# First period of a conditioned residual kernel rearranged: load order, staging, grouped matmuls, norms of the next tiles

## The edit

The change touches only the work of the first group. The loads are issued in another order, and several of them are staged in other buffers (two x tiles, b2 and the table rows in `ug`, the t and s tables in `tmp_b`, the affine matrix in the third gather buffer), so that two parts of the first layer's weight are loaded without waiting. GpSimd does the four reciprocal roots of x before the gathers, and the third gather waits for the styles. The norms of tiles 0 and 1 come later in VectorE's list, the styles and the first MLP matmuls earlier. The second MLP layer and batch_rows are issued chunk by chunk round the three quads, and batch_rows keeps three sums in three quads that are added by a product with three stacked identities (`fold`). Norms of tiles 4 and 5, the weight sum and the row sums of w2 move in VectorE's list; the sum of the x part is now kept in `ug`. The core of the diff:

```diff
-        stage_hi, stage_lo = early_hi["l1"], raw_w["l1"]
-        row_raw = stage_hi[:, 0, 0:3 * C * QUAD]
-        x_stage = {2: stage_hi[:, 1, :], 3: stage_hi[:, 2, :]}
-        b2_in = stage_hi[:, 3, :]
-        tab_raw = {"t": stage_lo[0:TROWS, 0, :], "s": stage_lo[0:TROWS, 1, :]}
-        aff_raw = stage_lo[:, 2:4, :]
         wm_in, wn_in, wr_in, wsum = early_hi["l1"], raw_w["l1"], raw_w["x"], ug
+        x_stage = {2: ug[:, 0, :], 3: ug[:, 1, :]}
+        b2_in, row_raw = ug[:, 2, :], ug[:, 3, 0:3 * C * QUAD]
+        tab_raw = {"t": tmp["b"][0:TROWS, 0, :], "s": tmp["b"][0:TROWS, 1, :]}
+        aff_raw = gb[:, 2, :, :]
...
+        fold = mx[0:TROWS, 3, :]
...
-            put("ids", pw_ids[:], idx_pw)
-            put("ids", k_ids[:], idx_k)
             load_xt(0)
-            put("aw", soft[:, 0, :], aw.rearrange("(a k) -> a k", a=1).to_broadcast([P, 6]))
-            put("mx", mx, mlp_x)
-            put("cols", cols[:], cols_in)
-            put("cmp", cmp[:], sel_cmp)
             put("ident", ident[:], eye)
             load_xt(1)
             put("x2", x_stage[2], x[2 * P:3 * P, :])
             put("x3", x_stage[3], x[3 * P:4 * P, :])
             load_sel(0)
+            put("cmp", cmp[:], sel_cmp)
+            put("ids", pw_ids[:], idx_pw)
+            put("ids", k_ids[:], idx_k)
+            put("aw", soft[:, 0, :], aw.rearrange("(a k) -> a k", a=1).to_broadcast([P, 6]))
             put("tab_t", tab_raw["t"], tab_src[0])
             put("tab_s", tab_raw["s"], tab_src[1])
             put("w_t", raw_w["t"], w1_part(1))
             for c in range(C):
                 load_xT(0, c)
+            put("mx", mx, mlp_x)
+            put("aff", aff_raw, square(affine_t))
+            put("cols", cols[:], cols_in)
             put("w_s", raw_w["s"], w1_part(5))
-            put("row", row_raw, row_src)
-            put("b2", b2_in, b2_row.rearrange("(a d) -> a d", a=1).to_broadcast([P, D]))
             put("w1", w1_in[0:32, 3, :], res_w1)
             put("w1", w1_in[0:64, 2, :], noi_w1)
             put("w1", w1_in[:, 0:2, :], square(mem_w1))
+            put("mrows", mrows, mlp_rows)
+            put("row", row_raw, row_src)
             put("w_h", raw_w["h"], w1_part(0))
-            put("mrows", mrows, mlp_rows)
             for m in range(3):
                 put(f"m{m}", m_in[m], square(mlp_w2[m]))
-            put("aff", aff_raw, square(affine_t))
+            put("b2", b2_in, b2_row.rearrange("(a d) -> a d", a=1).to_broadcast([P, D]))
+            put("w_m", wm_in, w1_part(2))
+            put("w_n", wn_in, w1_part(3))
+            load_xt(4)
+            load_xt(5)
             sp.wait_ge(mlp1_mm, 1)
             put("w_r", wr_in, w1_part(4))
-            load_xt(4)
-            load_xt(5)
-            sp.wait_ge(row_lo_done, 1)
-            sp.wait_ge(b2_ready, 1)
-            sp.wait_ge(a1_done, 4)
-            put("w_m", wm_in, w1_part(2))
-            for n in "ts":
-                sp.wait_ge(tab_ready[n], 1)
-            sp.wait_ge(style_ready, 1)
-            put("w_n", wn_in, w1_part(3))
-            sp.wait_ge(mlp2_mm, 2)
+            sp.wait_ge(mlp2_mm, 1)
             put("w_w2", raw_w["w2"], square(int_w2))
             sp.wait_ge(wn_added, 1)
-            sp.wait_ge(batch_mm["n"], 1)
+            sp.wait_ge(batch_mm, 1)
             put("w_l1", raw_w["l1"], square(weight_t))
...
+                if t == 2:
+                    pool.wait_ge(style_ready, 1)
...
+            rstd_x(0)
+            rstd_x(1)
+            rstd_x(2)
+            rstd_x(3)
+            pool.wait_ge(ld["ids"], 32)
             gather_gb(0)
             gather_gc(0)
             gather_gb(1)
-            rstd_x(0)
-            rstd_x(1)
-            gather_gb(2)
-            rstd_x(2)
-            rstd_x(3)
             rstd_a(0)
             gather_gc(1)
+            gather_gb(2)
             rstd_a(1)
             gather_gc(2)
             rstd_a(2)
...
+            split_rows(0)
             for n in "ts":
                 act.wait_ge(ld[f"tab_{n}"], 16)
                 nc.scalar.activation(tab[n][:], tab_raw[n], ACT.Copy).then_inc(tab_hi[n], 1)
-            split_rows(0)
             act.wait_ge(aw_ready, 1)
             act.wait_ge(ld["w_t"], 16)
             high("t", raw_w["t"], wsm[:, 1:2])
             split_t(0, 0)
             split_t(0, 1)
-            gate(0)
-            gate(1)
+            split_t(0, 2)
 
             for i in range(GROUPS):
                 n, more = i + 1, i + 1 < GROUPS
                 if i:
                     u_out(i - 1, 3)
-                split_t(i, 2)
                 if i:
+                    split_t(i, 2)
                     split_sum(i - 1)
                 split_t(i, 3)
                 if not i:
+                    gate(0)
                     act.wait_ge(ld["w_s"], 16)
                     high("s", raw_w["s"], wsm[:, 5:6])
                 split_s(i, 0)
                 split_s(i, 1)
+                if not i:
+                    gate(1)
...
+                    act.wait_ge(mlp1_add, 1)
+                    nc.scalar.activation(mh, mh, ACT.Silu).then_inc(mlp_act, 1)
+                    act.wait_ge(ld["w_h"], 16)
+                    high("h", raw_w["h"], wsm[:, 0:1])
                     gate(2)
                 split_h(i, 1)
                 split_s(i, 3)
                 split_h(i, 2)
-                if not i:
-                    act.wait_ge(ld["w_h"], 16)
-                    high("h", raw_w["h"], wsm[:, 0:1])
-                    act.wait_ge(mlp1_add, 1)
-                    nc.scalar.activation(mh, mh, ACT.Silu).then_inc(mlp_act, 1)
                 gate(i * TPG + 3)
                 split_h(i, 3)
                 if i:
@@ -545,21 +544,23 @@
                     split_x(i, c)
                 if not i:
                     act.wait_ge(ld["w_m"], 16)
+                    act.wait_ge(a1_done, TPG)
+                    act.wait_ge(b2_ready, 1)
+                    act.wait_ge(row_lo_done, 1)
                     nc.scalar.activation(wsum[:], wm_in, ACT.Copy, scale=wsm[:, 2:3]).then_inc(wm_scaled, 1)
                     act.wait_ge(wx_sum, 1)
-                    act.wait_ge(mlp2_mm, 3)
-                    high("x", raw_w["x"], 1.0)
-                    act.wait_ge(batch_mm["n"], 1)
-                    nc.scalar.activation(mh[0:QUAD, :], uy[0:QUAD, 0, :], ACT.Copy).then_inc(batch_copied, 1)
+                    act.wait_ge(mlp2_mm, 1)
+                    high("x", wsum[:], 1.0)
+                    gate(n * TPG)
+                    act.wait_ge(batch_mm, 1)
+                    nc.scalar.activation(mh, uy[0:TROWS, 0, :], ACT.Copy).then_inc(batch_copied, 1)
                     act.wait_ge(w2_mean, 1)
                     for c in range(C):
                         nc.scalar.activation(w_hi["w2"][:, c, :], raw_w["w2"][:, c, :], ACT.Identity, bias=ssum[:, c:c + 1]).then_inc(hi_done["w2"], 1)
-                    act.wait_ge(ld["w_l1"], 16)
-                    nc.scalar.activation(squares, raw_w["l1"], ACT.Square).then_inc(l1_sq, 1)
...
                 add_be(i, 3)
                 if not i:
+                    act.wait_ge(ld["w_l1"], 16)
+                    nc.scalar.activation(squares, raw_w["l1"], ACT.Square).then_inc(l1_sq, 1)
                     filled(act, "dcoef")
                     high("l1", raw_w["l1"], 1.0)
...
+            pick_rows(0)
+            low_rows(0)
             for n in "ts":
                 dve.wait_ge(tab_hi[n], 1)
                 q = slice(QUAD, 2 * QUAD)
                 nc.vector.tensor_tensor(tab[n][q, :], tab_raw[n][q, :], tab[n][q, :].bitcast(F32), ALU.subtract).then_inc(tab_ready[n], 1)
-            dve.wait_ge(ld["cmp"], 16)
-            pick_rows(0)
-            low_rows(0)
-            first_norm(0)
-            second_norm(0)
             make_t(0, 0)
             make_t(0, 1)
             low("t", wsm[:, 1:2])
             low_t(0, 0)
             make_t(0, 2)
             low_t(0, 1)
-            first_norm(1)
-            second_norm(1)
+            first_norm(0)
 
             for i in range(GROUPS):
                 n, more = i + 1, i + 1 < GROUPS
                 f = n * TPG
-                low_t(i, 2)
                 if i:
+                    low_t(i, 2)
                     add_square(i - 1, 3)
                 make_t(i, 3)
+                if not i:
+                    low_t(i, 2)
+                    second_norm(0)
                 make_s(i, 0)
                 if i:
                     low_sum(i - 1)
                 low_t(i, 3)
                 if not i:
                     low("s", wsm[:, 5:6])
+                    bank = filled(dve, "styles")
+                    dve.wait_ge(ld["cols"], 16)
+                    nc.vector.scalar_tensor_tensor(out=style[:], in0=bank[:, 0:C * BATCH].rearrange("p (c b) -> p c b", c=C), scalar=GAIN,
+                                                   in1=cols[:, COL_AFFB, :].unsqueeze(2).to_broadcast([P, C, BATCH]),
```

(138 more changed lines are left out.)

## What the kernel has to compute

```python
# x: (8, 1024, 512) float32; 8192 tokens of 512 features
def block0(x, ...):
    h = ln(x, pw_g[pathway], pw_b[pathway])        # gathered rows of a 500-row table
    h = ln(h, cp_g[kind], cp_b[kind])              # 5 rows
    t = ln(x, tm_g[kind], tm_b[kind])              # 5 rows
    m = x + mlp_ln(cond_512, mem_*)[:, None]       # one row per batch element
    n = x + mlp_ln(cond_64, noi_*)[:, None]
    r = x + mlp_ln(fside, res_*)[:, None]
    s = ln(x, ms_g[scale], ms_b[scale])            # 3 rows
    w = softmax(aw)
    cat = concat([w[0]*h, w[1]*t, w[2]*m, w[3]*n, w[4]*r, w[5]*s])
    return mlp_ln(cat, int_*)                      # 3072 -> 512 silu 512 -> 512, then ln
def mlp_ln(s, W1, b1, W2, b2, g, b):
    return ln(silu(s @ W1 + b1) @ W2 + b2, g, b)
def block1(x, w, weight, ...):                     # modulated linear layer
    styles = w @ (affine_w / 16).T + affine_b
    y = (x * styles) @ weight.T * rsqrt(sum((weight * styles)**2))
    return clip(y + bias, -256, 256)
x = x + block0(x, ...)
out = x + block1(x, cond_512, ...)
```

## The kernel as it stood

| | |
|---|---|
| median of 3 runs | 1284.67 us (1284.22 to 1287.51) |
| profiled execution, own time | 1286.94 us |
| its span | 1285.1 us |
| TensorE matmul busy | 1223.4 us (95%) |
| VectorE busy | 945.4 us (74%) |
| ScalarE busy | 542.3 us (42%) |
| GpSimd busy | 212.3 us (17%) |
| mean granted TensorE clock | 0.984 of full |

### One profiled run, no edit

How to read it: one execution, slowest core, us unless ns; L and a number is a source line. 1 busy time by engine, 2 the same in 40 slices (tenths; PEclk the granted TensorE clock), 3 DMA queues, 4 the chain that set the end, 5 groups by cost and what they waited for, 6 DMA issues and landing times.

```text
span 1285.1 us, 15260 instructions
## 1 busy us (share of the span) xinstructions
PE 1223.4 (95%) x5304; PEld 958.1 (75%) x5304; DVE 945.4 (74%) x1752; ACT 542.3 (42%) x836; POOL 212.3 (17%) x262
## 2 busy tenths in 40 slices
PE   3797799999999999999999999999999999999996
PEld 2464587887878787787878788787878878787884
DVE  6627588796868778786868878686877878687736
ACT  2312534436353433535353443635344353535352
POOL 3101021120202121020112112021212102011000
PEclk9999799999999999999999999999999999999998
DMA  9632123141322324132232314122231413222001
GB/s 301 210 139 98 38 91 113 33 140 56 99 80 91 113 69 128 31 123 69 87 105 91 108 38 139 56 93 86 90 113 57 138 34 118 65 89 97 26 1 66
DMA packets 51932, 119.44 MB, mean 93 GB/s; under 512 B 6416, under 2 KB 6800, under 8 KB 51760
## 3 DMA queue, kind: packets, MB, share of 16 engines
q1 hardware_dynamic: 37520, 68.12, 16.5%
q0 software_dynamic: 14336, 50.34, 12.2%
HBM read 101.66 MB, written 16.78 MB: 92 GB/s over the span
## 4 chain that ended last, share of the span: by engine, by line
PE 49%; DVE 28%; issue 9%; ACT 6%; DMA 5%; POOL 2%; SPq 0%; DVEq 0%; POOLq 0%; ACTq 0%
PE pre L1029 10%; PE pre L1033 9%; PE pre L1036 9%; DMA gc<-cp_table,k_ids 4%; PE uy L1078 3%; PE uy L1079 3%; PE uy L1081 3%; DVE ug L750 3%; DVE lo_b L707 3%; DVE lo_a L757 3%; PE turn L1008 3%; ACT tmp_c L453 2%; PE turn L992 2%; DVE raw L623 2%; DVE gb L646 2%
## 5 line engine op out<-in xcount | busy, mean ns | idle before, releaser
L425 ACT ACTIVATE gb<-gb,ra 128x512 f32<-128x512 f32 x64 | 46.3, 724 | 222.1 <-DVE gb L659 208.7
L357 POOL DMA_INDIRECT gb<-pw_table,pw_ids x64 | 67.1, 1049 | 393.2 <-PE turn L992 377.7
L1078 PE MATMUL uy<-hi_c,w_hi_w 128*128 128x512 f32 x256 | 106.7, 417 | 2.9 <-ACT hi_c L455 2.3
L1081 PE MATMUL uy<-lo_c,w_hi_w 128*128 128x512 f32 x256 | 106.3, 415 | 0.1
L1091 PE MATMUL uy<-hi_a,w_hi_l 128*128 128x512 f32 x256 | 101.2, 395 | 4.7 <-ACT hi_a L483 4.7
L1094 PE MATMUL uy<-lo_a,w_hi_l 128*128 128x512 f32 x256 | 101.5, 396 | 0.7 <-DVE lo_a L757 0.7
L1092 PE MATMUL uy<-hi_a,w_lo_l 128*128 128x512 f32 x256 | 101.0, 395 | 0.0
L1079 PE MATMUL uy<-hi_c,w_lo_w 128*128 128x512 f32 x256 | 100.6, 393 | 0.0
L1061 PE MATMUL pre<-lo_b,w_hi_x 128*128 128x512 f32 x256 | 99.6, 389 | 0.0
L1059 PE MATMUL pre<-hi_b,w_hi_x 128*128 128x512 f32 x256 | 99.6, 389 | 0.0
L1060 PE MATMUL pre<-hi_b,w_lo_x 128*128 128x512 f32 x256 | 99.6, 389 | 0.0
(11 more groups left out here) (200 smaller groups left out, 2893.3 us busy)
## 6 DMA issues: line engine op xcount, KB each, us to landing
xT<-x_turned SPq DMA_DIRECT2D x64, 256.0 KB, 2.8
out_turned<-xT SPq DMA_DIRECT2D x64, 256.0 KB, 2.0
xt<-x_in SPq DMA_DIRECT2D x62, 256.0 KB, 2.6
sel_in<-sel_ids SPq DMA_DIRECT2D x16, 192.0 KB, 2.4
gb<-pw_table,pw_ids POOLq DMA_INDIRECT x64, 5.1
gc<-cp_table,k_ids POOLq DMA_INDIRECT x64, 4.2
raw_t<-int_w SPq DMA_DIRECT2D x1, 1024.0 KB, 12.0
raw_s<-int_w SPq DMA_DIRECT2D x1, 1024.0 KB, 14.6
```

The costliest lines, as they stand in the source:

```text
L1078: pe.matmul(bank, w_hi["w2"][:, c, cut], hi["c"][:, c, :], start=c == 0, stop=False)
L1081: last = pe.matmul(bank, w_hi["w2"][:, c, cut], lo["c"][:, c, :], start=False, stop=c == C - 1)
```

## Expected

In the first group, TensorE's consecutive work and its waits for VectorE were taken as the limits. Savings of 9.5 + 9 + 7 - 2 = 23.5 us, 22 after new waits, gave 1262.5 us, between 1253 and 1273.

## Measured

The kernel now needs 1.8% less time.

| | before | after |
|---|---|---|
| median | 1286.07 us (4 runs, 1284.22 to 1287.51) | 1262.80 us (4 runs, 1262.16 to 1265.02) |
| ratio, 95% interval | | 0.9823 [0.9802, 0.9844] |
| profiled execution, own time / span | 1286.94 / 1285.1 us | 1263.24 / 1261.5 us |
| TensorE busy | 1223.4 us (95%) | 1214.6 us (96%) |
| VectorE busy | 945.4 us (74%) | 945.0 us (75%) |

The account below looks back on a forecast made before the run.

Parts of the forecast that it names:

- The products: Second MLP layer and batch_rows, issued round three quads, take 3.5 to 4 us each: 3 plus 6.5, 9.5 us saved.
- The stall before the second layer: At 122 to 137 us TensorE waits about 14 us; two norms and the weight sum move earlier on VectorE: 9 saved.
- The start: Tile 0's norm yields to t chunks; styles, first MLP layer, h weight earlier: 2 us plus 5 before the h part.
- The demodulation: Squares of the last weight now follow ScalarE's other work and may hold the demodulation up by 2 us.
- The sum: First-group savings of 9.5 + 9 + 7 less 2 give 23.5 us, 22 after some is lost to new waits.
- That the saving reaches the end: From the second group on TensorE is over 90% busy, so what the first group saves should reach the end.
- The way to a slower kernel: In-order waits on GpSimd and VectorE push norms behind the x part, loads late: about 1290 us; slower by over 0.3%: 0.03.

## Review

### Why the prediction was right

The kernel became 23.3 us faster, 1286.07 to 1262.80 us; 22 were forecast. The main cause is that in the first group two limits were shortened together: TensorE's small products, and VectorE's list of work between the end of the small MLPs and the second layer. The products (two sets of 24 passes) took 7.2 us instead of 17.5, and the stall before the second layer 4.35 us instead of 15.41. They are worth more together than apart: with the grouped products alone in the kernel before the gain was 2.5 us (1283.28 us), and with everything but the grouped products it was 13.2 us (1272.85 us). The remaining 7.6 of the 23.3 us come only with both.

- **The products, 9.5 us forecast, 10 measured.** Two sets of 24 matmul passes were expected to take 8 times 0.43 us when issued round three quads of 32 columns. They took 3.56 and 3.60 us instead of 7.04 and 10.43, and with just these loops put back the kernel took 1272.85 us, 10.05 more. The trace shows three passes starting within 0.02 us of each other and no longer than one. The Trainium skill, "TensorE: Matmul & The Clock Gate", section "Part 3: Packing small matmuls", gives 2.38 times for three column tiles; here 10.43 / 3.60 is 2.9 times, and the measurement decides.
- **The stall before the second layer, 9 us forecast, 11.1 measured.** It shrank from 15.41 to 4.35 us between the end of the x part and the second layer. The forecast had two norms and the weight sum move into VectorE's idle time, and left 5 us for what stays behind. It had two steps of this wrong. Only tile 4's norm moved there; tile 5's still runs behind the low half of x, at 95.10 us, and what moved besides is the row sums of w2 (2.28 us). With the norm of tile 4 put back 5.8 us were lost (1268.58 us), and a wait of 2.72 us for a gather reappeared between two norms. And the weight sum does not belong to this stall: with it and the row sums of w2 put back 6.3 us were lost (1269.11 us), but as a wait of 6.67 us before the x part, while the second layer followed the x part no later than in the kernel after.
- **The start (tile 0's norm made room for the t chunks; styles, first MLP layer and h weight came earlier), 7 us forecast, 4.3 by the trace up to the last h tile, and about 1.4 more from the styles' products, which left the stretch behind it.** This term was the estimate without rows behind most of it, and a little too large: 5.7 us instead of 7. With ScalarE's high half of the h weight back behind the third h chunk the kernel took 1266.52 us, and with tile 0's norm and the first loads back 1265.27 us. Both were measured beside a kernel before of 1287.50 us, and neither loss is clear of noise in the times; in the traces the second layer began 2.45 and 3.35 us later. Tile 0's norm back made the first t product 4.9 us later and the last h tile still 4.2, so the start is not made up on the way.
- **The demodulation, 2 us lost as forecast, 2.0 measured.** The squares of the last weight end at 126.9 us on ScalarE and the products that need them start at 127.01, after a wait of 1.75 us that the kernel before did not have.
- **The sum.** It added the terms as if each were worth its own time. That step was wrong, though the number did not suffer, because all of the change was made: for the products alone 9.5 us would have been far off, as 6.06 us came back as a wait for a row copy that hangs, through ScalarE, on VectorE's weight sum. That the sum of 23.5 us lies so near the measured 23.3 is in part luck: the stall was 2.1 us more than forecast, the start 1.3 us less, and the new waits, for which 1.5 us were set aside, already lie inside the measured stretches.
- **That the saving reaches the end.** From the second group's first t product to the end the two kernels took 1129.1 and 1130.3 us.
- **The way to a slower kernel.** The forecast's was new waits in the in-order lists of GpSimd and VectorE, ending at 1290 us. There were such waits on VectorE, but of 1.29 us for batch_rows, 1.40 us for an x tile and 0.82 us for a gather. On GpSimd the third gather did wait for the styles and was issued at 34.97 us, and tile 2's norm, which needs it, began at 44.17 us without a wait.

### What to carry to other kernels

Where a small one-time computation and a second engine's list run side by side up to the same product, measure both against that product: what is saved on the one that is not last turns into a wait, here 6.06 us, until the other is shortened too. Small products with 32 output rows and 128 rows of depth are best issued round the quads pass by pass (3.56 us here for 24 passes); issued quad by quad they overlapped only at the seams (7.04 us). Work of a later stage that waits for nothing (statistics, norms, weight sums) goes into the time in which the other engine's long run holds everything up, and a wait for a gather behind it can vanish too (2.72 us here).

### What the runs showed of the hardware that was not expected

- Issued quad by quad, one quad's passes began before those of the quad ahead were through: in the kernel before a pass of the second matrix starts at 73.31 us and one of the first, issued earlier, at 73.74 us. The three sets took 7.04 us, not 24 x 0.43 = 10.3.
- The first MLP layer, 8 passes in three quads with 32, 64 and 128 rows of depth, took 3.85 us in both kernels, 0.48 us a pass: no gain from three quads in that order and with those depths. Whether order or depth is the reason wasn't tried.
- A low clock cost time here only where TensorE was what was waited for. After the wait of 3.75 us before the second layer the clock was granted at 0.50, the 1.2 GHz level, and passes started 0.43 us apart where they do so 0.23 us apart at full clock. With the weight sum and the row sums put back the wait there was 1.51 us and the clock stayed at 1.00. Yet the first 12 passes of the second layer took 5.26 us in after and 5.24 us there, and the whole stretch to the demodulation 16.25 and 16.13 us. At full clock these passes started 0.31 to 0.52 us apart, not 0.23, as ScalarE delivers a hidden chunk for three of them every 1.24 us. It did cost time in the x part behind the wait of 6.06 us, with the grouped products alone in the kernel before: 2.1 us more from its first pass to its last. The first window is of after, the second of the run with the sums put back:

```profile
110.70:116.00 5.30, 5.24 (x12) 3.62 (x13) 3.96 (x6) 4.18 (x7) 0.00 (x0) 0.50 0.01 2
```

```profile
117.50:122.50 5.00, 4.81 (x12) 1.93 (x12) 3.81 (x6) 4.16 (x7) 0.00 (x0) 1.00 0.00 2
```

- The demodulation is 32 products of the same code in all kernels, during which TensorE is busy throughout, but the clock differed there. From its start to the first product behind it, it took 3.50 us at a clock of 1.00 with the grouped products alone in the kernel before, 4.43 us at 0.78 in before, 4.23 us at 0.84 in after, and 6.48 us at 0.53 with the high half of the h weight put back. For the next 5 us the clock was 0.51 in before and 0.50 in after, but 1.00 with the grouped products alone, and from there to the end that run took 1127.1 us against 1129.1 and 1130.3. So differences of 2 to 3 us between single executions can come from this alone. What decides it is open.
